# Storing prepared weight operands in seven pieces, and four buffers for the residual in the last stage

### Which function is being tuned?

```python
x = _layernorm(x + attn(x, wq, wk, wv, wo))            # 16 heads of 128, rope, softmax, no mask
x = _layernorm(x + ffn(x, wq_gate, s_gate, wq_up, s_up, wq_down, s_down))

def _qlinear(x, wq, scale):                            # weights are int32 in 0..255
    W = (wq.astype(jnp.float32) - 128.0) * scale[:, None]
    return jnp.einsum('bsd,hd->bsh', x, W)
# ffn: _qlinear(silu(_qlinear(x, gate)) * _qlinear(x, up), down), hidden width 5632
```

### Which lines change?

The store of the prepared operands at steps 11 and 31 of a head (1280 KB and 512 KB in two transfers) becomes seven transfers of 256 KB, one every second step from step 44 on, sixteen steps for each half of a group; each stands behind that step's other transfers. VectorE's second set of operand work moves from steps 21, 22, 26, 27, 28 to 18, 19, 21, 22, 24. `XC` gets four buffers instead of two; the two new ones share their place with `TMP` of the last tile.

```diff
-OFF_XC = 24 * KB
+OFF_XC = (24 * KB, 26 * KB, 200 * KB, 202 * KB)
-    TMP = [f32(OFF_TMP + i * 2048, 128, 512) for i in range(2)]
+    TMP = XC[2:4]
@@ SP's queue, attention
-                if 1 <= h <= 11 and r in (11, 31):
-                    u = 2 * (h - 1) + (r == 31)
+                if s >= 44 and (s - 44) // 16 < NWU and (s - 44) % 2 == 0 and (s - 44) % 16 < 14:
+                    u, i = (s - 44) // 16, (s - 44) % 16 // 2
                     kg, o = u // 2, u % 2 * 1024
                     s_.wait_ge(dve_wp, 5 * (u + 1))
-                    s_.dma_start(out=w_sp[0:5, kg, :, o:o + 1024].rearrange("i p c -> p i c"),
-                                 in_=WPS.rearrange("p (i c) -> p i c", c=1024)).then_inc(wps_st, 16)
-                    s_.dma_start(out=w_sp[5:7, kg, :, o:o + 1024].rearrange("i p c -> p i c"),
-                                 in_=WPR[u % 2][:, 2048:4096].rearrange("p (i c) -> p i c", c=1024)
-                                 ).then_inc(wpr_st[u % 2], 16)
+                    if i < 5:
+                        s_.dma_start(out=w_sp[i, kg, :, o:o + 1024], in_=WPS[:, i * 1024:(i + 1) * 1024]).then_inc(wps_st, 16)
+                    else:
+                        s_.dma_start(out=w_sp[i, kg, :, o:o + 1024],
+                                     in_=WPR[u % 2][:, (i - 3) * 1024:(i - 2) * 1024]).then_inc(wpr_st[u % 2], 16)
@@ GpSimd's queue, load of the next weights
-                    g.wait_ge(wpr_st[u % 2], 16 * (u // 2))
+                    g.wait_ge(wpr_st[u % 2], 16 * 2 * (u // 2))
@@ GpSimd's queue, last stage
-                    if x + t8 >= 2:
-                        g.wait_ge(dve_f2, x + t8 - 1)
-                    g.dma_start(out=XC[(x + t8) % 2], in_=x1f[r:r + 128, o:o + 512]).then_inc(xc_ld[(x + t8) % 2], 16)
+                    if x + t8 >= 4:
+                        g.wait_ge(dve_f2, x + t8 - 3)
+                    g.dma_start(out=XC[(x + t8) % 4], in_=x1f[r:r + 128, o:o + 512]).then_inc(xc_ld[(x + t8) % 4], 16)
...
+            g.wait_ge(dve_hs, 10 * NQ)
             xc_load(0, 0, 2, 1)
@@ VectorE
-                        v.wait_ge(wps_st, 16 * u)
+                        v.wait_ge(wps_st, 16 * 5 * u)
...
-                if 1 <= h <= 11 and r in (21, 22, 26, 27, 28):
-                    w_operands(2 * (h - 1) + 1, (21, 22, 26, 27, 28).index(r))
+                if 1 <= h <= 11 and r in (18, 19, 21, 22, 24):
+                    w_operands(2 * (h - 1) + 1, (18, 19, 21, 22, 24).index(r))
...
-                v.wait_ge(xc_ld[x % 2], 16 * (x // 2 + 1))
+                v.wait_ge(xc_ld[x % 4], 16 * (x // 4 + 1))
                 v.wait_ge(dve_f1, x + 1)
-                v.tensor_tensor(c, c, XC[x % 2], AL.add).then_inc(dve_f2, 1)
+                v.tensor_tensor(c, c, XC[x % 4], AL.add).then_inc(dve_f2, 1)
```

More of the change, by code:

```diff
@@ L87 @@
 OFF_ROW = tuple(56 * KB + i * 8 * KB for i in range(8)) + tuple(136 * KB + i * 8 * KB for i in range(8))
-OFF_TMP = 200 * KB
 OFF_C = 204 * KB
@@ L205, in build_program @@
     AS = [bf16(OFF_AS[i], 128, 1024) for i in range(NAS)]
-    XC = [f32(OFF_XC + i * 2048, 128, 512) for i in range(2)]
+    XC = [f32(OFF_XC[i], 128, 512) for i in range(4)]
     ROW = [f32(OFF_ROW[i], 128, 2048) for i in range(16)]
-    TMP = [f32(OFF_TMP + i * 2048, 128, 512) for i in range(2)]
+    TMP = XC[2:4]
     SGC = f32(OFF_SG, 128, NHT)
@@ L272, in build_program @@
     sd_ld = sem("sd_ld")
-    xc_ld = [sem(f"xc_ld{i}") for i in range(2)]
+    xc_ld = [sem(f"xc_ld{i}") for i in range(4)]
     out_st = [sem(f"out_st{i}") for i in range(3)]
@@ L453, in _ @@
                     s_.wait_ge(pe_gu, 7 * NB)
-                    s_.wait_ge(wps_st, 16 * NWU)
+                    s_.wait_ge(wps_st, 16 * 5 * NWU)
                     for i in range(2):
-                        s_.wait_ge(wpr_st[i], 16 * NKG)
+                        s_.wait_ge(wpr_st[i], 16 * 2 * NKG)
                         s_.wait_ge(h_st[i], 16 * 14)
@@ L545, in _ @@
                 if h == 13:
-                    g.wait_ge(wps_st, 16 * NWU)
+                    g.wait_ge(wps_st, 16 * 5 * NWU)
                     for i in range(2):
-                        g.wait_ge(wpr_st[i], 16 * NKG)
+                        g.wait_ge(wpr_st[i], 16 * 2 * NKG)
                 if h in (13, 14):
@@ L1316, in _ @@
                     v.wait_ge(pe_dn, 8 * 13 + bk + 1)
+                    if bk == 0:
+                        v.wait_ge(dve_f2, 64)
                     if bk >= 2:
```

### What did one profiled run look like?

The page is one execution under the profiler, slowest core; times in us unless marked ns, Lnnn a source line. Parts: engine busy times, 40 slices in busy tenths (PEclk is TensorE's granted clock), DMA queues, the critical chain, the costliest instruction groups (busy, mean ns, idle before and its releaser), DMA issues.

```text
span 3203.8 us, 43125 instructions; the slowest of 8 cores (3186.4 to 3203.8 us)
## 1 busy us (share of the span) xinstructions
PE 2992.7 (93%) x13792; PEld 1340.1 (42%) x13792; DVE 2096.2 (65%) x2664; ACT 1033.7 (32%) x1331; POOL 435.3 (14%) x454
## 2 busy tenths in 40 slices
PE   6799998899998989899999999999999999999985
PEld 2344443344443444344444444444444444444432
DVE  1677777777776666544788888888887840115656
ACT  0555554455554555331222222222222211110021
POOL 1000000000000000000233333333332310001111
PEclk9999999999999999899999999999999999999997
DMA  9467877877777545598687665666687644446676
GB/s 149 75 103 122 128 115 122 115 124 125 117 121 102 74 68 81 158 222 248 132 155 141 120 132 119 122 129 130 121 193 159 125 107 148 145 151 200 201 243 213
DMA packets 242697, 444.74 MB, mean 139 GB/s; under 512 B 91056, under 2 KB 146608, under 8 KB 222640
## 3 DMA queue, kind: packets, MB, share of 16 engines
q0 software_dynamic: 37408, 190.86, 36.2%
q1 hardware_dynamic: 205072, 251.13, 31.3%
HBM read 455.42 MB, written 126.75 MB: 182 GB/s over the span
## 4 chain that ended last, share of the span: by engine, by line
PE 70%; DMA 18%; DVE 5%; issue 3%; SPq 2%; ACT 1%; POOL 0%; DVEq 0%; ACTq 0%; POOLq 0%
PE PS L820 13%; PE PS L654 12%; DMA AB<-rl_sp 7%; PE PS L746 7%; DMA rl_sp<-AB 6%; PE PS L797 4%; PE PS L808 4%; PE PS L803 4%; PE PS L789 4%; PE PS L722 4%; PE PS L772 4%; PE PS L782 4%; PE PS L776 4%; PE PS L671 4%; DMA AB<-x1f 3%
## 5 line engine op out<-in xcount | busy, mean ns | idle before, releaser
L654 PE MATMUL PS<-AB 128*128 128x512 bf16 x2816 | 708.3, 386 | 84.7 <-DVE AB L1065 83.5
L869 ACT ACTIVATE AB<-PS 128x1024 bf16<-128x1024 f32 x512 | 523.4, 1023 | 570.0 <-PE PS L671 549.4
L820 PE MATMUL PS<-AB 128*128 128x512 bf16 x2464 | 539.3, 381 | 31.8 <-DVE AB L1246 28.1
L1083 DVE TENSOR_TENSOR AB<-AB 128x1024 f32<-128x1024 f32 x384 | 468.6, 1220 | 113.3 <-ACT AB L869 105.6
L654 PEld LDWEIGHTS PS<-AB 128*128 128x128 bf16 x2816 | 273.7, 99 | 418.8 <-issue 114.1
L820 PEld LDWEIGHTS PS<-AB 128*128 128x128 bf16 x2464 | 241.4, 98 | 329.6 <-issue 45.1
L722 PE MATMUL PS<-AB 128*128 128x512 bf16 x1024 | 315.7, 391 | 27.7 <-DMA AB<-AB 23.4
L905 ACT COPY AB<-PS 128x512 f32<-128x512 f32 x264 | 154.0, 585 | 544.3 <-PE PS L772 401.3
L671 PE MATMUL PS<-AB 128*128 128x512 bf16 x1024 | 313.7, 389 | 2.3 <-DVE AB L1017 2.3
L746 PE MATMUL PS<-AB 128*128 128x512 bf16 x1024 | 224.0, 382 | 0.0
L1246 DVE TENSOR_TENSOR AB<-AB,PS 128x512 f32<-128x512 f32 x88 | 59.1, 684 | 235.1 <-PE PS L820 231.1
(11 more groups left out here) (96 smaller groups left out, 2922.4 us busy)
## 6 DMA issues: line engine op xcount, KB each, us to landing
AB<-wg_c POOLq DMA_DIRECT2D x44, 1024.0 KB, 10.4
AB<-wu_c POOLq DMA_DIRECT2D x44, 1024.0 KB, 9.2
a_sp<-AB SPq DMA_DIRECT2D x44, 896.0 KB, 9.2
AB<-w_sp SPq DMA_DIRECT2D x77, 512.0 KB, 7.2
AB<-a_sp SPq DMA_DIRECT2D x154, 256.0 KB, 3.4
w_sp<-AB SPq DMA_DIRECT2D x22, 1280.0 KB, 10.7
AB<-wd_c POOLq DMA_DIRECT2D x22, 1024.0 KB, 15.5
AB<-rl_sp SPq DMA_DIRECT2D x64, 256.0 KB, 7.8
```

The source lines that it names most:

```text
L654: mm = t.matmul(bank(6 + G % 2)[:, 0:512], w[:, di * 128:(di + 1) * 128], XT[:, di * 2048 + c * 512:di * 2048 + (c + 1) * 512], start=(di ...
L820: return t.matmul(bank(bk)[:, 0:512], AS[(n * NKG + kg) % NAS][:, o * 512 + tt * 128:o * 512 + (tt + 1) * 128], WS[(n // 2 * NKG + kg) % N ...
L869: sc.activation(P[u % NP], bank(2 * (u % 2), 2)[:, 0:1024], AF.Exp, bias=-C_SHIFT, scale=ASCL).then_inc(act_exp, 1)
L1083: v.tensor_tensor(ACC[m % 2], ACC[m % 2], P[s % NP], AL.add).then_inc(dve_acc, 1)
```

### How fast was the old version?

| | |
|---|---|
| time, median of 3 runs | 3215.91 us (3203.93 to 3666.77) |
| the profiled execution | 3205.45 us; span of its slowest core 3203.8 us |
| PE, DVE, ACT, POOL busy | 2992.7, 2096.2, 1033.7, 435.3 us |
| chain that ended last | PE 70%, DMA 18%, DVE 5%; of the DMA `AB<-rl_sp` 7% and `rl_sp<-AB` 6% |
| operand stores (22 pairs), first and last issue | 185.0 and 1016.9 us from the start |
| operand stores to landing (1280 KB) | median 10.7 us |
| RB loads `AB<-rl_sp` to landing (256 KB) | median 7.8 us |
| weight loads `AB<-wd_c` to landing | median 15.5 us |

### Faster or slower?

The kernel now needs 4.5% more time.

The changed kernel is slower: the ratio to the kernel before is 1.0448, 95% interval [1.0375, 1.0521]; the executions that the ratio rests on took 3344 to 3368 us. (The plain medians, 3359.7 and 3320.89 us, are not compared, since some executions of either kernel had one die at a lower clock; the ratio leaves those out.) The forecast was 3145 us, faster. The profiled execution took 3367.62 us, on a core with a span of 3366.1 us.

The account below looks back on a forecast made before the run. PE was taken to bound both places changed, idling there for a chain through SP's queue. 3213 - 56 (attention) - 12 (last stage) = 3145 us, range 3100 to 3212; faster by over 2% 0.50, within 2% 0.45, slower 0.05.

Parts of the forecast that it names:

- 56 us there: Attention: two thirds of about 84 us, lost as stores on SP's queue delay the reciprocals and cost clock, come back.
- 12 us in the last stage: Last stage: four XC buffers take about half of one 23.7 us PE wait for VectorE's eviction of product 12.
- the third of the gain that would not come back: Attention: V's transposes on SP's queue, later weight loads meeting RB loads, denser VectorE work, fifth-piece wait; none priced singly.
- the 68 us of gain: Whole kernel: the 56 us in attention and 12 us in the last stage, set against about 88 us of possible loss.
- the instance that the prediction read: Attention: reciprocals' store issued at 632.56 behind the odd operand store, RB load 9.4 us later; VectorE sat 9.03 us.
- the strongest way to the other side: Attention: late weight loads hold VectorE some 8 us in most of 22 halves, half passed to PE; about 3235 us.
- The link that the prediction names: Attention, SP's queue: operand store delays reciprocals' store, whose landing the RB load awaits; VectorE, then PE, wait; 9.4 us once.
- VectorE's denser work: Attention, around steps 18 to 24: VectorE's work is denser, part of what stays unrecovered; no size of its own.
- the 110 more transfers: SP's queue: 110 more issues, with no bytes added, cost PE nothing.
- the rest: Attention: the part of the loss expected to stay, including VectorE's wait for the fifth piece; that wait got no size.

### Why was the prediction wrong?

The prediction argued that whole operand stores on SP's queue delay the small store and load of the reciprocals, which VectorE and then PE wait for; that pieces would give back 56 us there; that four buffers (`XC`) for x1, the residual that the last stage adds, would give 12 us in the last stage; 3145 us in all. The measured ratio is 1.0448, slower.

**The main cause.** `WPS`, from which VectorE's prepared operands are stored, is one buffer, and its five pieces leave one every second step. VectorE wants to overwrite it at step 3 or 19 of a head's 32, and the fifth piece is issued at step 4 or 20, on the same queue behind the load that brings the reciprocals back (the RB load), which itself waits for the reciprocals' small store to land. VectorE waited 217.2 us for that piece in 21 of 22 halves, and PE, which needs the ropes that stand behind it in VectorE's program, stood idle 197.9 us. With a second `WPS` buffer and everything else of the change in place, VectorE's wait is gone, PE's is 6.3 us, and the ratio goes from 1.0448 to 0.969 [0.9667, 0.9714]: one wait made the difference between 4.5% slower and 3.1% faster.

**The step that failed.** The prediction named this wait, in half a sentence, as part of the third of the gain that would not come back ("where it also waits for the fifth piece"), and gave it no price. The profile before had what a price needs: a step took 2.45 us, and a 256 KB transfer on this queue (the RB load) 7.8 us to land. A piece issued a step after VectorE wants the buffer is so an estimated 10 us late, in 21 halves 210 us against the 68 us of gain, and later still where the RB load ahead of it is held for the small store, 9.4 us in the instance that the prediction read. The wait at step 3 against the piece of step 4 was not seen at all; only the one at steps 18 to 24 was. And the strongest way to the other side that the prediction named was the wrong one: VectorE's waits for the later weight loads are 14.2 us in 4 instances, not 8 us in most halves, and none with two buffers.

**What was right, in part.** The direction of the gain. PE's wait for the reciprocals was 83.5 us before, 30.9 us in the changed kernel and 27.4 us with the second buffer. With the second buffer, where nothing hides the gain, the stretch of the stores runs at 2.28 us a step (795 us / 348) against 2.45 before (832 / 340): 55 us over 340 steps, 43 of them idle time of PE and 12 busy time. That 56 were forecast is in part luck. The kernel with two buffers gains 3.1%, some 100 us, where 68 were forecast in all. Its profiled execution is 94 us shorter than the one before: 55 in this stretch, 13 behind attention and some 25 elsewhere in attention, for which the prediction has no term; 9 of these lie ahead of the first reciprocals, where the two kernels do the same.

The link that the prediction names is also weaker than it says. From the issue of the small store of step 2 to that of the RB load that waits for it, the timelines give a median of 10.2 us before and still 7.9 us with pieces and two buffers (heads 2 to 11); for the small store of step 18 it grew from 2.5 to 4.7 us (heads 1 to 10). So most of the delay at step 2 stays when no whole operand store stands ahead; what else makes it was not tested.

The granted clock of the stretch is 1.00 with two buffers against 0.96 before, with PE idle for 22.6 us instead of 65.1. In the changed kernel it is 0.90: each of the 21 long stalls (6.5 to 13.8 us) is followed by matmuls at the lower of the two levels, 1.2 GHz (in one head a projection's six matmuls right behind the stall took 2.77 us, at full clock 1.46 us). Of the 237 us between the two kernels' stretches 199 are idle time of PE (221.8 less 22.6), nearly all of it behind the rope, and 38 are PE busy longer (810.25 less 772.44); 2% of the changed kernel's matmul records are missing, so the split is not exact.

**The last stage.** PE's longest wait for VectorE's eviction fell from 23.7 to 7.0 us, and with four `XC` buffers alone to 11.5 us. Part of it came back as waits for the loads of `a_sp` (3.7 us before, 11.4 us in the changed kernel), so that PE's idle time in front of these products fell from 31.8 to 20.9 us. What follows attention is 13 to 25 us shorter in all five kernels that have four buffers. The 12 us of the forecast hold in size, though alone the ratio, 0.9977 [0.9946, 1.0009], does not show them.

**The rivals.** VectorE's denser work is not the cause: with the two whole stores put back and VectorE's steps still moved the ratio is 0.9992 [0.9943, 1.0041]. Nor are the 110 more transfers: they are all still there in the kernel with two buffers. With VectorE's second set of steps put back to the old ones (21 to 28), VectorE's waits in the second half of a head, now at step 22, shrink to under 5 us and those at step 3 stay at 7 to 9.6 us; of VectorE's 217.2 us 101.3 are left, of PE's 197.9 us 62.6, and the ratio is 1.0086. So the time falls with this wait, and only with the second buffer, where none is left, does the change pay.

The Trainium skill's page "Perfetto Trace Analysis" (DMA Optimizations) says that splitting transfers into smaller chunks may let some start sooner. Here splitting paid only with a buffer to spare: split stores gave 0.969 with two buffers and 1.0448 with one. The Trainium skill's page "Trainium Kernel Development and Optimization" (Best Practices) advises double-buffering so that transfers and compute overlap; the same pair of numbers agrees.

Not settled is why the small store of the reciprocals lands later in the changed kernel than in the one with two buffers, though the same pieces stand around it. Two other ways out were not tried: a piece in every step, which might free the one buffer in time, and the fifth piece ahead of the RB load on the queue.

### What carries over to other kernels?

A store that is spread out holds its source buffer until its last piece has landed (here 217.2 us of VectorE's waits). Before spreading one, write down for each buffer the step at which it is wanted again and the step at which its last piece leaves, with all that stands ahead of that piece in its queue, waits included; if the second is later, the buffer needs a twin, as here, or perhaps (not tried here) the pieces a shorter spacing. And a wait that is named in a forecast has to be priced, per instance and times the instances, before it goes into "the rest".

### What did the runs show of the hardware?

The 2 KB store of the reciprocals is far from a constant. Its median time to landing is 3.9 us before, 5.3 us in the changed kernel and 3.0 us with two buffers, and 2.5 us in the two kernels with whole stores and four `XC` buffers. At the start of one head of the changed kernel, where pieces and other loads are under way, 12.66 us pass from its issue to that of the load that waits for it (625.76 to 638.42). The issues of the changed kernel (KB each, median us to landing):

```profile
w_sp<-AB SPq DMA_DIRECT2D x154, 256.0 KB, 7.6
...
AB<-rl_sp SPq DMA_DIRECT2D x64, 256.0 KB, 6.1
...
rl_sp<-AB SPq DMA_DIRECT2D x64, 2.0 KB, 5.3
```

A piece of 256 KB takes 7.6 us in the median, and 7.0 and 6.5 us in the two other kernels that have pieces. A whole store of 1280 KB took 10.7 us in the kernel before, and 7.9 and 7.6 us in the two others that have it. So a piece has a fifth of the bytes, but lands hardly sooner than a whole store, and the time until a buffer is free is set by the last piece's issue plus nearly a whole store's landing.

The granted clock can also be low without any stall of PE: in the profile of the kernel with four `XC` buffers alone it was 0.82 from 414 to 562 us and 1.00 from 672 to 720 us, with PE busy for all of either stretch: 593 matmuls in 148 us against 234 in 48 us. No run here shows what sets it.
